# Third layer of a four-layer transformer: the rows of the next-but-one sequence are normalised ahead of the projection, into the attention-output buffer, and turned earlier in the plan

### Which function is being tuned?

```python
# x: (4, 512, 288) float32, four layers of the same shape; every layer has its own weights
def layer(x, c, ...):
    shift_msa, scale_msa, gate_msa, shift_mlp, scale_mlp, gate_mlp = split(silu(c) @ ada_w + ada_b, 6)
    x = x + gate_msa * attention(modulate(layernorm(x), shift_msa, scale_msa))   # 16 heads of 18
    x = x + gate_mlp * mlp(modulate(layernorm(x), shift_mlp, scale_mlp))          # 288 -> 1152 -> 288
    return x
# the first layer's mlp is a mixture of 4 experts; in the third layer (the one changed here)
# each sequence of 512 is treated as rows of a batch with its own attention:
def attention(x):                       # x: (n, t, d)
    q, k, v = split(x @ qkv_w + qkv_b)
    out = softmax(q @ k.T * dh ** -0.5) @ v
    out = out.transpose(0, 2, 1, 3).reshape(n, t, d)
    return out @ proj_w + proj_b
```

### What was edited?

For i = 7 to 10, `mid(i)` now normalises the rows of unit i + 2 right after the attention output has been turned, and ScalarE writes them to OT instead of XN, as soon as the last transpose of OT is done. The turn of these rows reads OT. Between the normalisation of unit i and its turn one step of the feed-forward is left instead of four (`W_MID`), and the step that stood after the late normalisation is gone. The next load of the attention output into OT waits also until the turned chunks have been written. All other units keep the old order.

```diff
-    def normed(i, slot, m):
-        put("xn", i, slot, m, vw[0])
+    def normed(i, slot, m, turned=None):
+        put("xn", i, slot, m, vw[0], turned)
+        in_ot[n_xn[0]] = turned is not None
...
     def mid(i):
         L, b = i // 4, i % 4
         yield from turn_o((i + 1) % 2)
+        early = (i + 1) // 4 == 2
+        if early:
+            while i + 2 not in stats_of:
+                finish_bg(1)
+            normed(i + 2, 0, stats_of[i + 2], o_turned[0])
         for q in range(QT):
             bk = project(i, q)
             later(bk[0], residual, i, q, bk, 0)
             yield
             settle(bk[0])
         yield from norm(i)
-        for _ in range(W_MID):
+        for _ in range(1 if early else W_MID):
             yield
         yield from turn_x(norm_of[i], (i + 1) % 2, L, 2, b)
         rows_turned.add(i)
-        if i + 2 < NI:
+        if i + 2 < NI and not early:
...
-        if (i + 1) // 4 == 2:
+        if early:
             while last_fc1[0] < i - 1:
                 yield
             yield from turn_x(norm_of[i + 2], i % 2, (i + 2) // 4, 0, (i + 2) % 4)
...
                 elif kind == "otr":
-                    i, outs, n, turned = a
+                    i, outs, n, turned, turned_x = a
                     w.wait_ge(s_sw[0], outs[0])
                     w.wait_ge(s_sw[1], outs[1])
                     w.wait_ge(s_ahi, turned)
+                    w.wait_ge(s_tn, turned_x)
...
                 if kind == "xn":
-                    i, slot, m, stored = a
+                    i, slot, m, stored, turned = a
                     b = i % 4
-                    w.wait_ge(s_vw, stored)
+                    rows = XN
+                    if turned is None:
+                        w.wait_ge(s_vw, stored)
+                    else:
+                        rows = OT
+                        w.wait_ge(full[turned[0]], turned[1] + 1)
                     w.wait_ge(s_stat, m)
                     for q in range(QT):
-                        e.activation(XN[:, q, :], X[:, b * QT + q, :], ACT.Identity,
+                        e.activation(rows[:, q, :], X[:, b * QT + q, :], ACT.Identity,
...
                 elif kind in ("turnx", "turnx2"):
-                    c, slot, m, (bk, n), *_ = a
+                    c, slot, m, (bk, n), *_, ot = a
+                    rows = OT if ot else XN
...
-                            t = e.transpose(PS[bk][:, q * 128:(q + 1) * 128], XN[:, q, c * 128:(c + 1) * 128], ID[:, :])
+                            t = e.transpose(PS[bk][:, q * 128:(q + 1) * 128], rows[:, q, c * 128:(c + 1) * 128], ID[:, :])
```

More of the change, by code:

```diff
@@ L253, in plan @@
     norm_of, last_res = {}, [(0, 0)] * B
-    n_xn, slot_free = [0], [0, 0]
+    n_xn, slot_free, in_ot = [0], [0, 0], {}
     def stats(i, slot):
@@ L290, in turn_x @@
                 n_turn2[0] += 1
-                put("turnx2", c, slot, m, bk, L, b, mf_ready[L, 1], a_free[slot])
+                put("turnx2", c, slot, m, bk, L, b, mf_ready[L, 1], a_free[slot], in_ot[m])
                 later(bk[0], put, "turnx2_lo", c, slot, bk, n_turn2[0])
@@ L297, in turn_x @@
             f = next_hf()
-            put("turnx", c, slot, m, bk, L, b, f, mf_ready[L, 0], a_free[slot], hf_free[f])
+            put("turnx", c, slot, m, bk, L, b, f, mf_ready[L, 0], a_free[slot], hf_free[f], in_ot[m])
             n_turn[0] += 1
@@ L304, in turn_x @@
             settle(bk[0])
-    n_o = [0]
+    n_o, o_turned = [0], [None]
     def turn_o(slot):
@@ L314, in turn_o @@
             a_ready[slot] = ("free", bk)
+            o_turned[0] = bk
             yield
@@ L568, in at2_steps @@
             put("vt1", v_done[0])
-        put("otr", i, tuple(sw), n_otr[0], n_o[0])
+        put("otr", i, tuple(sw), n_otr[0], n_o[0], n_turn[0])
         pb_free[2] = ("sw", tuple(sw))
@@ L1269, in act_program @@
                 if kind == "xn":
-                    i, slot, m, stored = a
+                    i, slot, m, stored, turned = a
                     b = i % 4
-                    w.wait_ge(s_vw, stored)
+                    rows = XN
[4 more added lines that the diff above has]
+                        w.wait_ge(full[turned[0]], turned[1] + 1)
                     w.wait_ge(s_stat, m)
                     for q in range(QT):
-                        e.activation(XN[:, q, :], X[:, b * QT + q, :], ACT.Identity,
+                        e.activation(rows[:, q, :], X[:, b * QT + q, :], ACT.Identity,
                                      bias=NB[:, slot, q:q + 1], scale=RS[:, slot, q:q + 1]).then_inc(s_xn, 1)
                 elif kind == "turnx":
-                    c, slot, m, (bk, n), L, b, f, mf, _, old = a
+                    c, slot, m, (bk, n), L, b, f, mf, _, old, _ = a
                     np_ = 128 if c < 2 else 32
@@ L1287, in act_program @@
                 elif kind == "turnx2":
-                    c, slot, m, (bk, n), L, b, mf, old = a
+                    c, slot, m, (bk, n), L, b, mf, old, _ = a
                     np_ = 128 if c < 2 else 32
@@ L1679, in pe_program @@
                         if c < 2:
-                            t = e.transpose(PS[bk][:, q * 128:(q + 1) * 128], XN[:, q, c * 128:(c + 1) * 128], ID[:, :])
+                            t = e.transpose(PS[bk][:, q * 128:(q + 1) * 128], rows[:, q, c * 128:(c + 1) * 128], ID[:, :])
                         else:
-                            t = e.transpose(PS[bk][0:32, q * 128:(q + 1) * 128], XN[:, q, 256:C], ID[:, :])
+                            t = e.transpose(PS[bk][0:32, q * 128:(q + 1) * 128], rows[:, q, 256:C], ID[:, :])
                     t.then_inc(full[bk], 1)
```

### What did one profiled run look like?

How to read it: one execution, slowest core, us unless ns; L and a number is a source line. 1 busy time by engine, 2 the same in 40 slices (tenths; PEclk the granted TensorE clock), 3 DMA queues, 4 the chain that set the end, 5 groups by cost and what they waited for, 6 DMA issues and landing times.

```text
span 2257.0 us, 38969 instructions
## 1 busy us (share of the span) xinstructions
PE 2033.0 (90%) x15592; PEld 1509.0 (67%) x15592; DVE 1335.6 (59%) x2940; ACT 1143.6 (51%) x1705; POOL 207.4 (9%) x311
## 2 busy tenths in 40 slices
PE   6978899899989998999799899899888898999898
PEld 4347388658966994788375657788786556464658
DVE  4757637756774767476556673462444849484833
ACT  2444624574655456445626464552443464637373
POOL 2000001202100211012010000011000000000001
PEclk9787989899989999999889999998898998999999
DMA  5333332343333233333322313346254141314011
GB/s 158 77 123 57 100 95 72 79 111 86 89 77 106 72 89 76 96 94 88 94 72 35 103 17 65 73 88 109 34 95 130 7 121 26 99 11 115 9 14 25
DMA packets 204731, 173.97 MB, mean 77 GB/s; under 512 B 54822, under 2 KB 164678, under 8 KB 204550
## 3 DMA queue, kind: packets, MB, share of 16 engines
q1 hardware_dynamic: 197974, 158.76, 30.1%
q0 software_dynamic: 6576, 12.71, 2.1%
HBM read 125.57 MB, written 40.11 MB: 73 GB/s over the span
## 4 chain that ended last, share of the span: by engine, by line
PE 63%; DVE 18%; ACT 12%; DMA 3%; issue 2%; SPq 2%; POOL 0%; ACTq 0%; POOLq 0%; DVEq 0%
PE PSA L1856 16%; PE PSA L1871 13%; DVE MX L1496 7%; PE PSA L1647 5%; PE PSA L1760 5%; PE PSA L1737 5%; ACT PB L1345 4%; PE PSA L1707 4%; PE PSA L1750 4%; PE PSA L1719 2%; DVE FL L1396 2%; PE PSA L1780 1%; ACT FH L1375 1%; PE PSA L1670 1%; DVE HH L1626 1%
## 5 line engine op out<-in xcount | busy, mean ns | idle before, releaser
L1496 DVE TENSOR_REDUCE MX<-PSA 128x1 f32<-128x512 f32 x768 | 490.4, 682 | 296.9 <-PE PSA L1737 293.2
L1856 PE MATMUL PSA<-A,FH 128*128 128x256 f32 x2520 | 445.3, 292 | 12.5 <-DVE HH L1626 9.6
L1871 PE MATMUL PSA<-FH,HH 128*128 128x288 f32 x2016 | 447.7, 313 | 2.0 <-DVE HH L1626 2.0
L1382 ACT ACTIVATE HH<-PSA 128x512 fp32r<-128x512 f32 x252 | 150.4, 597 | 572.5 <-PE PSA L1856 567.3
L1345 ACT ACTIVATE PB<-PSA 128x1024 f32<-128x1024 f32 x384 | 370.9, 1025 | 102.5 <-PE PSA L1750 101.8
L1856 PEld LDWEIGHTS PSA<-A,FH 128*128 128x128 f32 x2520 | 364.9, 195 | 34.6 <-issue 17.3
L1871 PEld LDWEIGHTS PSA<-FH,HH 128*128 128x128 f32 x2016 | 329.7, 195 | 42.3 <-issue 38.0
L1871 PE MATMUL PSA<-FL,HH 128*128 128x288 f32 x1008 | 303.7, 301 | 0.0
L1737 PE MATMUL PSA<-KS,QS 54*128 54x512 f32 x768 | 226.1, 517 | 40.0 <-DVE MX L1496 14.0
L1255 POOL TENSOR_TENSOR X<-X,TM 128x288 f32<-128x288 f32 x128 | 101.1, 808 | 1496.7 <-DVE TM L1561 1496.6
L1760 PE MATMUL PSA<-PB,VT 128*32 128x512 f32 x1536 | 219.6, 637 | 0.0
(11 more groups left out here) (166 smaller groups left out, 2261.5 us busy)
## 6 DMA issues: line engine op xcount, KB each, us to landing
qkd<-HH SPq DMA_DIRECT2D x48, 504.0 KB
ST<-in_L_cond_w SPq DMA_DIRECT2D x51, 432.0 KB
ST<-in_L_cond_w SPq DMA_DIRECT2D x102, 192.0 KB
QS<-qkd SPq DMA_DIRECT2D x88, 144.0 KB
KS<-qkd SPq DMA_DIRECT2D x88, 144.0 KB
QS<-qkd SPq DMA_DIRECT2D x144, 72.0 KB
KS<-qkd SPq DMA_DIRECT2D x144, 72.0 KB
ST<-in_L_cond_w SPq DMA_DIRECT2D x153, 48.0 KB
```

The source lines that it names most:

```text
L1382: e.activation(r(HH[u][:, 0, :]), PS[bk][:, :], gelu)
L1496: e.reduce_max(MX[p // 2 % 2][:, col:col + 1], PS[bk][:, :], axis=AX.X).then_inc(free[bk], 1)
L1856: m = e.matmul(PS[bk][:, s_ * 256:(s_ + 1) * 256], r(w_), r(x_[:, half * 256:(half + 1) * 256]), start=(z == 0), stop=(z == 6))
L1871: m = e.matmul(PS[bk][:, 0:C], r(HH[u][:, c, tk]), r(w_), start=False, stop=(j == NCH - 1 and z == 2))
```

### How long did it take before?

| | |
|---|---|
| Time, median of 3 runs | 2259.31 us (2259.09 to 2262.7) |
| Span of the profiled execution | 2257.0 us |
| TensorE matmuls busy | 2033.0 us (90%) |
| TensorE weight loads busy | 1509.0 us (67%) |
| VectorE busy | 1335.6 us (59%) |
| ScalarE busy | 1143.6 us (51%) |
| GpSimd busy | 207.4 us (9%) |
| Chain that ended last, by engine | PE 63%, DVE 18%, ACT 12%, DMA 3%, issue 2%, SPq 2% |

### What did the forecast say?

TensorE, busy for 90% of the span, was taken to set the time. Savings of 10.7, about 3 and some 3 us made 16 to 17; less about 2 left 15 us, giving 2244 us, range 2236 to 2254 us.

### What happened to the run time?

Change in run time: -0.45%.

The changed kernel takes 2248.29 us, the median of 7 runs (2241.14 to 2262.72), against 2259.31 us for the kernel before (7 runs, 2253.74 to 2263.84). The ratio is 0.9955, with a 95% interval of 0.9934 to 0.9976. A second set, 12 runs of the same kernel beside 17 of before on one chip, gave 2248.03 us and a ratio of 0.9961 (0.9940 to 0.9982). The gain is about 9 to 11 us by the medians. That is inside the range that was forecast, and less than the 15 us of the forecast itself.

The account below looks back on a forecast made before the run.

Parts of the forecast that it names:

- The stall for the row pass goes, 10.7 us: At the third layer's four seams, TensorE's stalls of 1.7, 3.3, 2.9 and 2.8 us should go, 10.7 us together.
- ScalarE has only begun to write the rows, since they share XN (the buffer of the normalised rows) with rows turned a moment before: Reason given for TensorE's 10.7 us stall at the third layer's four seams: the next-but-one unit's rows share XN.
- About 3 us of the waits behind the stall go with it: Behind the seam stalls, scores wait again for ScalarE's pass over turned rows; about 3 us saved, an estimate.
- The second seam will not pay in full, since the row maxima are queued behind weights: Second seam: row maxima issued at 1502.9 us behind weights, DMA engines 0.96 busy until 1510 us; about 2 us taken off.
- The strongest rival: Scores wait for row maxima at all four seams, so time stays about 2257 us; within 0.2% had chance 0.11.
- Some 3 us come from matmuls that no longer run at the low clock: Work behind the seam stalls runs at 0.56 of 2.4 GHz; avoiding that saves some 3 us, an estimate.
- The earlier turn of the unit's own rows may cost a few tenths: In the feed-forward, turning unit i's own rows earlier may cost a few tenths of a microsecond.

### Why was the forecast right in direction and too large?

The cause of the gain is that the rows of the next-but-one sequence are ready when TensorE comes to turn them. Before, TensorE stood 10.7 us at the four passages from a feed-forward to the next attention of the third layer (the seams) for ScalarE to write them. With the rows written early, into the attention-output buffer, that wait is zero. With this half of the change alone (the turn of the unit's own rows at its old distance) the kernel took 2246.5 us beside 2256.5 us before, and all of the wait was gone. With the other half alone (the steps moved, the rows still late) 9.2 us of the wait were left. The whole change is worth 9 to 11 us in plain medians (2248.3 us from 2259.3 us in the first set), where 15 us had been forecast.

A second measure takes out the granted TensorE clock, which differs from run to run: a line fitted through 125 runs gives 1.76 us for 0.001 of mean clock, and "at an equal clock" is what is left beside it. By it the whole change is worth 7.0 us (+-1.3), the early rows alone 6.3 us (+-1.5), and the moved steps alone nothing (+0.4 us, +-1.6). The moved steps alone took 2251.4 us in plain median, though, 5.1 us under before, at a higher mean clock (0.9365 beside 0.932). Whether the moved steps raised the clock is not shown.

- "The stall for the row pass goes, 10.7 us": right. The trace of the changed kernel has no such wait, and the transposes lie in the feed-forward.
- "ScalarE has only begun to write the rows, since they share XN (the buffer of the normalised rows) with rows turned a moment before": true of the order, but not all of the reason. When ScalarE began, XN had been free for 2.9, 3.2, 2.5 and 2.5 us in the four seams, and ScalarE had been busy all that time with its passes over the rows just turned, which stood ahead in its order. The three passes over the last chunk alone take 2.2 us. The change moved the rows out of XN and also ahead in ScalarE's order, and no run separates the two. Writing the rows to XN as before, but ahead of those last three passes, might have won up to some 2 us a seam (an estimate from these times); that was not tested.
- "About 3 us of the waits behind the stall go with it": wrong, and this is the step that failed. In the four seams the scores and the projection waited 5.7 us behind the stall before (3.0 for ScalarE's pass, 2.2 for VectorE's last chunk, 0.5 for the residual product) and 10.3 us after (2.6, 6.7 and 1.0). A further 1.3 us appeared at the end of the feed-forward. All TensorE's waits from the v projection ahead of the feed-forward to the second group of scores, summed over the four passages, fell from 26.2 to 21.3 us. The stall had covered a chain of passes behind it: turned rows go through ScalarE and then VectorE, which also has the feed-forward's residual products and, in the second seam, weight splits to do. With the stall gone TensorE arrives earlier at the end of that chain, and the chain did not get much shorter.
- What made it longer in the last three seams was named by one run. Where VectorE's passes now overlap GpSimd's residual adds, they take 0.90 and 1.17 us instead of 0.42 and 0.69 us. With the adds cut to 8 of 288 columns they took 0.41 to 0.69 us, and TensorE's wait for them fell from 6.7 to 3.4 us. So 3.3 of the 4.5 us by which that wait had grown are the two engines meeting. Before, they met in the first seam only, and there they no longer do. The Trainium skill, SBUF — State Buffer, section "SBUF: two separate sides", says that GpSimd and a VectorE instruction that is in a two-port mode or has two inputs in SBUF share one pair of ports, and that whichever takes it first blocks the other for a whole instruction. The trace agrees: casts and subtractions that read SBUF grew by 0.4 to 0.5 us, while a subtraction that reads PSUM kept its 0.68 us beside the adds in the kernel before. In which mode the casts ran the trace does not show.
- "The second seam will not pay in full, since the row maxima are queued behind weights": the seam did fall short, for another reason. The maxima's transfers were issued from 1498.8 us behind the weights, as before, and the scores started at 1503.6 us, released by ScalarE. The seam gave its gain back in the 3.6 us wait for VectorE behind the first score group: its waits went from 6.9 to 8.1 us. The strongest rival, that the scores wait for the maxima everywhere, fell with it; no seam shows such a wait.
- "Some 3 us come from matmuls that no longer run at the low clock": not settled. In the four stretches TensorE was busy for 250.0 us before and for 238.3 and 245.8 us in two traces of the changed kernel, whose third stretch alone was granted 0.85, 0.93 and 0.85. So the busy time fell by 11.7 or by 4.2 us, beside a single trace of before. Mean granted clock over the runs was 0.932 before and 0.933 after, which by 1.76 us for 0.001 is 1 to 2 us and within its own noise. One pair of traces can't price a clock that differs from run to run.
- "The earlier turn of the unit's own rows may cost a few tenths": no transpose waits for XN in the four seams of the changed kernel. The 1.3 us that the feed-forward's second matmuls now wait for VectorE's hidden values (HH) belong mostly to the early rows: with these alone the wait was 1.2 us, with the moved steps alone 0.3 us. The earlier place of the next-but-one turn was worth about 2 us: with it held back until the feed-forward was over, the kernel was 2.3 us (+-1.7) slower at an equal clock, and equal in plain medians (2248.3 us).

So 10.7 us of waits were taken away and 5.8 us of others came in their place. The 4.9 us that this leaves are some 2 us short of the 7.0 us (+-1.3) at an equal clock, and that rest is not accounted for. With the 4.2 us less busy time of the second trace they make 9.1 us, near the 9 to 11 us of the plain medians; how much of that busy time is due to the change is open.

### What carries over to other kernels?

When a stall is removed, look at what other engines did during it. Work that lay under it is exposed, and work that it kept apart now collides, so don't count on the waits behind a stall to shrink with it: here they grew from 5.7 to 10.3 us. When rows come late, a second buffer that happens to be idle (here the attention output, already turned) lets them be written early, and here that gave the gain with TensorE's steps nearly as they were. Look first at what the writing engine does once the old buffer is free: here it was busy with passes that its order put ahead. Where the granted clock differs from run to run, compare waits in traces and times at an equal clock beside the plain medians, and take a second trace; the difference of two spans alone would have given 17 us here.

### What did the runs show of the hardware?

- TensorE can stop inside a burst of short matmuls with no semaphore to wait for. With 256 short matmuls (23 rows by 64 columns) in a row, all four seams paused for 1.0 to 3.9 us in the midst of the second 128, and a transfer of 0.02 MB of instructions lay about 2 to 3 us ahead of the end of each pause. In the changed kernel, with one projection step between the two groups, the trace shows no such pause; with GpSimd's adds cut, where the second group came earlier, it shows two of 0.4 us. The Trainium skill, Runtime: NRT & Kernel Launch, section "Instruction fetch mechanics", says that each engine's instruction memory is refilled in blocks of 16 KiB and that this is mostly hidden; the size of the transfers agrees, and here it was not hidden. That the fetch is the cause was argued from these times and not tested by itself.
- VectorE's cast of 128x512 took 0.42 us alone and 0.87 to 0.90 us beside GpSimd's adds in the changed kernel, its subtraction of two SBUF operands 0.69 and 1.17 to 1.19 us. GpSimd's two adds took 1.54 to 1.56 us where they met no such pass and 1.74 to 2.17 us where they did, in both kernels.
- The mean granted clock of single runs of the changed kernel lay between 0.927 and 0.939, and so did that of the kernel before. Two kernels lay above the others on average (0.9365 with the steps moved alone, 0.938 with the adds cut, beside 0.932 before), where single runs of one kernel scatter by 0.002 to 0.004. Why is open.
